# Two-layer graph network: layer 0's result turned by way of DRAM and VectorE, and the combine issued one projection sooner

### What is the reference?

```python
for l in range(2):
    m_left = einsum('bsh,oh->bso', h, W_left[l])
    m_right = einsum('bsh,oh->bso', h, W_right[l])
    u_left = einsum('bih,bjh->bij', h, m_left) / temper
    u_right = einsum('bih,bjh->bij', h, m_right) / temper
    u = u_left * adj_tri + u_left * diag_mask + u_right * swapaxes(adj_tri, 1, 2)
    delta_exp_u = exp(u) * adj
    attention = delta_exp_u / (sum(delta_exp_u, axis=2, keepdims=True) + 1e-10)
    h_lin = einsum('bsh,oh->bso', h, W_lin[l]) + b_lin[l]
    h = relu(_layer_norm(matmul(attention, h_lin), ln_a[l], ln_b[l]))
x = _layernorm(x + h)      # then the second network on the new x
```

### What was edited?

- Layer 0's result O of a group is stored tile by tile to a DRAM tensor, mid, as soon as each tile is scaled (one count of o_ready per tile instead of one per group).
- Eight loads bring it back in 32x32 blocks, four for tiles 0 and 1 and four for tiles 2 and 3; each half is loaded once its two stores have landed. SyncE issues the stores and six of the loads, ScalarE the other two. The blocks land in XB, which shares memory with the staging buffers for weights; two of the second network's first four weights are therefore loaded after the last turn.
- VectorE turns the blocks with three transposes into F, the tile that also takes x_t. ScalarE and VectorE then make the high and the low part from F instead of from PSUM. The twelve TensorE transposes and their three bank uses are gone.
- The three transposes stand on VectorE between the two maskings of the scores; the second exponential follows the high parts on ScalarE; the probabilities are split before the third and fourth H tile.
- The combine is issued after two projections instead of three, and VectorE scales all four tiles in one go.
- SyncE's next loads of x_t for group 0 come after the two turns, and the store of group 0's result after the loads of adj_t.

```diff
@@ -117,24 +117,24 @@
         self.next_x_in, self.next_a_in = sem("next_x_in"), sem("next_a_in")
         self.stored = [sem(f"stored{g}") for g in range(PAIR)]
         self.all_stored = (STEPS + 1) * 16
-def network0(nc, core, x, x_t, adj, adj_t, w_left, w_right, w_lin_t, b_lin, ln_a, ln_b, out):
+def network0(nc, core, x, x_t, adj, adj_t, w_left, w_right, w_lin_t, b_lin, ln_a, ln_b, mid, out):
+    LEAD = 2
+    BLOCK = 32
 
     def plan():
         order = []
         for k in range(INST):
             l, g = divmod(k, PAIR)
             pl, pg = divmod((k - 1) % INST, PAIR)
-            nl, ng = following(k)
-            order += [("N", l, g, i) for i in range(KC)]
+            order += [("N", l, g, i) for i in range(LEAD)]
             order += [("C", pl, pg, t) for t in range(GT)]
-            order += [("N", l, g, i) for i in range(KC, 2 * KC)]
-            order += [("H", l, g, t) for t in range(GT - 1)]
-            order += [("T", nl, ng, c) for c in range(KC)] if nl else []
-            order += [("H", l, g, GT - 1)]
+            order += [("N", l, g, i) for i in range(LEAD, 2 * KC)]
+            order += [("H", l, g, t) for t in range(GT)]
         return order
...
@@ -173,7 +173,10 @@
         scratch, scratch2 = sb("scratch", [P, 8]), sb("scratch2", [P, 4, GT])
 
 
-        raw = [sb(f"raw{i}", [P, KC, D]) for i in range(4)]
+        RAW = 4
+        staging = sb("staging", [P, RAW * KC * D])
+        raw = [staging[:, i * KC * D:(i + 1) * KC * D].rearrange("p (k h) -> p k h", k=KC) for i in range(RAW)]
+        XB = staging[:, 0:KC * GT * P].rearrange("p (h c n) -> p h c n", h=2, c=KC)
         stage = [r[:, :, :] for r in raw] + [o[:, 0:KC, :] for o in O]
 
         bank_full = sem("bank_full")
...
@@ -182,6 +185,7 @@
         xt_in, xt_lo = [sem(f"xt_in{c}") for c in range(KC)], sem("xt_lo")
         stored = core.stored
         ht_hi, n_hi = sem("ht_hi"), sem("n_hi")
+        y_out, xb_in, xt_made, t_lo = [sem(f"y_out{h}") for h in range(2)], sem("xb_in"), sem("xt_made"), sem("t_lo")
         u_full, u_masked, u_added = sem("u_full"), sem("u_masked"), sem("u_added")
         e_done, p_done, p_hi, p_lo = sem("e_done"), sem("p_done"), sem("p_hi"), sem("p_lo")
         hl_hi, hl_lo = sem("hl_hi"), sem("hl_lo")
...
@@ -194,6 +198,8 @@
 
         xg = x.rearrange("(g t p) d -> g p t d", p=P, t=GT)
         og = out.rearrange("(g t p) d -> g p t d", p=P, t=GT)
+        yg = mid.rearrange("(g t p) d -> g p t d", p=P, t=GT)
+        ybg = mid.rearrange("(g r i) (c q j) -> g q i c r j", r=GT * P // BLOCK, i=BLOCK, q=P // BLOCK, j=BLOCK)
         ag = adj.rearrange("(g t q) j i -> g q j t i", q=2, t=GT)
         atg = adj_t.rearrange("(g t q) i j -> g q i t j", q=2, t=GT)
         LEFT, RIGHT, LIN = range(3)
...
@@ -201,6 +207,16 @@
         mats = [(w[l], l, kind) for l in range(LAYERS) for kind, w in ((LEFT, w_left), (RIGHT, w_right), (LIN, w_lin_t))]
         HEAD_MATS = len(mats) // LAYERS
         WARM = 18
+        def load_blocks(engine, it, g, pair, part):
+            engine.wait_ge(y_out[pair], (it * PAIR + g + 1) * 32)
+            r = slice(pair * (2 * P // BLOCK), (pair + 1) * (2 * P // BLOCK))
+            for q in part:
+                rows = XB[q * BLOCK:(q + 1) * BLOCK, pair].rearrange("i c (r j) -> i c r j", j=BLOCK)
+                engine.dma_start(rows, ybg[g][q][:, :, r]).then_inc(xb_in, 16)
+        QUARTERS = P // BLOCK
 
         block = ctx.enter_context(nc.Block())
 
...
@@ -249,30 +265,40 @@
             blocks(AT[1], atg[1], a_in[1])
             for g in range(PAIR):
                 load_x(0, g)
-            for i in range(len(raw)):
-                sp.wait_ge(w_lo, (i + 1) * KC)
+            for i in range(2):
+                sp.wait_ge(w_lo, (i + 3) * KC)
                 next_weight(i)
+            def turn(it, g):
+                for t in range(GT):
+                    sp.wait_ge(o_ready, (it * PAIR + g) * GT + (t + 1))
+                    sp.dma_start(yg[g][:, t], O[g][:, t, :]).then_inc(y_out[t // 2], 16)
+                load_blocks(sp, it, g, 0, range(QUARTERS))
+                load_blocks(sp, it, g, 1, range(0, QUARTERS // 2))
 
             def step(it):
 
                 sp.wait_ge(a_free[0], it + 1)
                 blocks(A[0], ag[(it + 1) * PAIR], a_in[0])
-                for c in range(KC):
-                    sp.wait_ge(xt_lo, (it * PAIR + 1) * KC + c + 1)
-                    load_x_t(it + 1, 0, c)
                 sp.wait_ge(a_free[1], it + 1)
                 blocks(A[1], ag[(it + 1) * PAIR + 1], a_in[1])
+                turn(it, 0)
+                turn(it, 1)
 
                 sp.wait_ge(p_done, it * (2 * INST) + 2 * INST)
                 blocks(AT[0], atg[(it + 1) * PAIR], a_in[0])
-                sp.wait_ge(x_free[0], it + 1)
-                load_x(it + 1, 0)
+                for c in range(KC):
+                    sp.wait_ge(t_lo, (it * PAIR + 1) * KC + c + 1)
+                    load_x_t(it + 1, 0, c)
                 for c in range(KC):
                     sp.wait_ge(xt_lo, (it * PAIR + 2) * KC + c + 1)
                     load_x_t(it + 1, 1, c)
-                store(it, 0)
+                sp.wait_ge(x_free[0], it + 1)
+                load_x(it + 1, 0)
                 sp.wait_ge(p_done, it * (2 * INST) + 2 * INST + 2)
                 blocks(AT[1], atg[(it + 1) * PAIR + 1], a_in[1])
+                store(it, 0)
                 sp.wait_ge(x_free[1], it + 1)
                 load_x(it + 1, 1)
                 store(it, 1)
...
@@ -281,9 +307,13 @@
                 step(it)
             sp.wait_ge(a_free[0], STEPS)
             blocks(A[0], atg[0], core.next_a_in)
-            for i in range(len(raw), len(core.next_mats)):
-                sp.wait_ge(core.next_w_lo, i - len(raw) + 1)
+            for g in range(PAIR):
+                turn(STEPS - 1, g)
+            sp.wait_ge(xt_made, STEPS * PAIR * KC)
+            for i in range(2, RAW):
+                next_weight(i)
+            for i in range(RAW, len(core.next_mats)):
+                sp.wait_ge(core.next_w_lo, i - RAW + 1)
                 next_weight(i)
             sp.wait_ge(x_free[0], STEPS)
...
@@ -301,15 +331,6 @@
 
                 pe.wait_ge(drained, jobs.free(name, it))
                 return bank[jobs.bank_of[name]]
-            def head(it, l, g):
-                pe.wait_ge(o_ready, it * PAIR + g + 1)
-                for c in range(KC):
-                    ps = start(("T", l, g, c), it)
-                    for t in range(GT):
-                        last = pe.transpose(ps[:, t * P:(t + 1) * P], O[g][:, t, c * P:(c + 1) * P], ident[:, :])
-                    last.then_inc(bank_full, 1)
 
             def weight_ready(l, g, kind, k=KC - 1):
 
...
@@ -324,7 +345,7 @@
                         if l == 0:
                             pe.wait_ge(xt_lo, (it * PAIR + g) * KC + k + 1)
                         else:
-                            pe.wait_ge(drained, jobs.drained(("T", l, g, k), it))
+                            pe.wait_ge(t_lo, (it * PAIR + g) * KC + k + 1)
                     if c == 0:
                         weight_ready(l, g, side, k)
                     for j, (a, b) in enumerate(TERMS):
...
@@ -368,21 +389,18 @@
             def body(it, first=False, last=False):
                 for k in range(INST):
                     l, g = divmod(k, PAIR)
-                    nl, ng = following(k)
                     none_before = first and k == 0
-                    for i in range(KC):
-                        project_scores(it, l, g, i, GT if none_before and i == KC - 1 else 0)
+                    for i in range(LEAD):
+                        project_scores(it, l, g, i, GT if none_before and i == LEAD - 1 else 0)
                     if not none_before:
                         combine(it if k else it - 1, *divmod((k - 1) % INST, PAIR))
-                    for i in range(KC, 2 * KC):
+                    for i in range(LEAD, 2 * KC):
                         project_scores(it, l, g, i)
                     project(it, l, g, 0)
                     project(it, l, g, 1)
                     scores(it, l, g)
                     project(it, l, g, 2)
-                    if nl:
-                        head(it, nl, ng)
-                    project(it, l, g, 3, KC if last and k == INST - 1 else 0)
+                    project(it, l, g, 3, LEAD if last and k == INST - 1 else 0)
 
             body(0, first=True)
...
@@ -413,10 +431,10 @@
                 act.activation(HT[g][0][:, c, :], F[:, c, :], ACT.Copy).then_inc(ht_hi, 1)
 
             def split_t(it, l, g):
+                act.wait_ge(bank_full, jobs.done(("H", l - 1, g, GT - 1), it))
                 for c in range(KC):
-                    name = ("T", l, g, c)
-                    act.wait_ge(bank_full, jobs.done(name, it))
-                    act.activation(HT[g][0][:, c, :], bank[jobs.bank_of[name]][:, :], ACT.Relu).then_inc(ht_hi, 1)
```

(88 more changed lines are left out.)

### Where does the old version spend its time?

How to read it: one execution, slowest core, us unless ns; L and a number is a source line. 1 busy time by engine, 2 the same in 40 slices (tenths; PEclk the granted TensorE clock), 3 DMA queues, 4 the chain that set the end, 5 groups by cost and what they waited for, 6 DMA issues and landing times. The chain is left out here.

```text
span 1721.8 us, 31190 instructions
## 1 busy us (share of the span) xinstructions
PE 1680.1 (98%) x9758; PEld 1599.3 (93%) x9758; DVE 1307.8 (76%) x3062; ACT 723.4 (42%) x1654; POOL 933.5 (54%) x965
## 2 busy tenths in 40 slices
PE   9999999999999999999799999999999999999994
PEld 7989989999999999999699999999999999999994
DVE  5676775866767676775678887988888888888877
ACT  4243343334334333343344444544454454454442
POOL 5354454535435344444465756657566665656743
PEclk9999999999999999999899999999999999999997
DMA  8012120211202112120331130311303013130201
GB/s 264 12 62 62 41 83 3 76 43 40 82 3 82 40 58 61 40 62 26 86 82 20 56 62 19 79 18 55 61 25 87 4 55 61 37 79 2 72 1 37
DMA packets 167287, 91.94 MB, mean 53 GB/s; under 512 B 121664, under 2 KB 161088, under 8 KB 167232
## 3 DMA queue, kind: packets, MB, share of 16 engines
q1 hardware_dynamic: 167232, 91.25, 19.1%
HBM read 66.06 MB, written 25.17 MB: 53 GB/s over the span
## 5 line engine op out<-in xcount | busy, mean ns | idle before, releaser
L1005 PE MATMUL core_bank<-core_w,n_ht 128*128 128x384 f32 x3456 | 619.8, 336 | 2.8 <-DVE n_hb L1311 2.8
L1005 PEld LDWEIGHTS core_bank<-core_w,n_ht 128*128 128x128 f32 x3456 | 600.4, 188 | 3.1 <-DVE n_hb L1311 3.1
L331 PE MATMUL core_bank<-n_ht,core_w 128*128 128x512 f32 x1728 | 407.4, 392 | 1.1 <-DVE core_w L611 1.1
L331 PEld LDWEIGHTS core_bank<-n_ht,core_w 128*128 128x128 f32 x1728 | 325.2, 189 | 67.5 <-POOL n_ht L517 1.8
L1190 POOL TENSOR_TENSOR n_hl<-n_hb,n_hl 128x384 fp32r<-128x384 f32 x256 | 271.6, 1083 | 75.1 <-ACT n_hl L1108 75.1
L555 POOL TENSOR_TENSOR n_hl<-n_hb,n_hl 128x384 fp32r<-128x384 f32 x128 | 119.6, 945 | 207.2 <-ACT n_hl L441 207.2
L652 DVE TENSOR_TENSOR n_n<-core_bank,n_n 128x512 fp32r<-128x512 f32 x192 | 131.8, 688 | 113.2 <-ACT n_n L425 111.8
L354 PE MATMUL core_bank<-core_w,n_ht 128*128 128x384 f32 x1152 | 215.4, 337 | 0.0
L1108 ACT ACTIVATE n_hl<-n_hb 128x384 fp32r<-128x384 f32 x256 | 128.2, 521 | 203.7 <-DVE n_hb L1311 201.8
L425 ACT ACTIVATE n_n<-core_bank 128x512 fp32r<-128x512 f32 x192 | 114.3, 596 | 231.7 <-PE core_bank L331 231.7
L354 PEld LDWEIGHTS core_bank<-core_w,n_ht 128*128 128x128 f32 x1152 | 200.0, 188 | 2.5
(11 more groups left out here) (124 smaller groups left out, 2371.5 us busy)
## 6 DMA issues: line engine op xcount, KB each, us to landing
n_f<-in_x_t SPq DMA_DIRECT2D x48, 256.0 KB, 4.1
core_x<-in_x SPq DMA_DIRECT2D x16, 768.0 KB, 4.6
x<-core_o SPq DMA_DIRECT2D x16, 768.0 KB, 3.7
core_x<-x SPq DMA_DIRECT2D x16, 768.0 KB, 4.5
out<-core_o SPq DMA_DIRECT2D x16, 768.0 KB, 3.6
n_xb<-x SPq DMA_DIRECT2D x60, 192.0 KB, 4.0
core_a<-in_adj SPq DMA_DIRECT2D x32, 64.0 KB, 3.0
n_at<-in_adj_t SPq DMA_DIRECT2D x32, 64.0 KB, 3.0
```

The costliest lines, as they stand in the source:

```text
L331: last = pe.matmul(ps[:, :], lhsT=W[l][side][a][:, k, c * P:(c + 1) * P], rhs=HT[g][b][:, k, :], start=(k == 0 and j == 0), stop=(k == KC ...
L1005: last = pe.matmul(ps[:, 0:D], lhsT=HT[g][:, a, c, t * P:(t + 1) * P], rhs=W[l][m][b][:, c, :], start=(c == 0 and j == 0), stop=(c == KC - ...
```

### What were the times without the change?

| | |
|---|---|
| median of 3 runs | 1723.55 us (1722.16 to 1724.91) |
| the profiled execution | 1723.51 us, span 1721.8 us |
| TensorE (PE) busy | 1680.1 us, 98% |
| VectorE (DVE) busy | 1307.8 us, 76% |
| GpSimd (POOL) busy | 933.5 us, 54% |
| ScalarE (ACT) busy | 723.4 us, 42% |
| DMA packets | 167287, 91.94 MB |

### Did it help?

Change in run time: +1.4%.

The changed kernel takes 1747.58 us (1745.94 to 1750.2) against 1723.51 us before: a ratio of 1.0141, 95% interval 1.0123 to 1.0159. It is 24 us slower.

A forecast was written before the change was run, and what follows sets the result against it. TensorE, busy for 98% of the span, was taken to bound the kernel. 23.5 us removed, less 17.6 us of waits and about 1 us, left 5 us of gain: 1718 us, range 1702 to 1742.

The forecast's parts named there:

- The step that failed: TensorE's wait before layer 1's first projection in each turned group: 0.6 to 1.3 us, taken as 1.1.
- transposes removed: On TensorE, twelve layer-1 transposes per group vanish: 1.47 us in each of 16 groups, 23.5 us gained at most.
- cost of the 16 turns by way of DRAM: TensorE waits for layer 0's tiles returning through DRAM: 1.1 us per group, 17.6 us lost together.
- all the rest: The earlier combine costs 1 to 2 us once in the first step, hardly anything later; about 1 us in the sum.
- The chain to the first projection: From the combine's start: last block at 18.1 to 18.8 us, first split 21.4 to 22.1, TensorE's own work 20.8.
- The ends of the network: The earlier combine in the first step: 1 to 2 us lost once, as later probabilities have a microsecond to spare.
- The way to the other side: Stores and blocks collide with SyncE's surrounding loads, each group waits 2.7 us: 1745 us; slower by over 0.2% had 0.30.

### Why was the prediction wrong, and where the 24 us are?

The prediction was a gain of 5 us; the time came out 24 us longer, above its range.

**The main cause.** Layer 0's result comes back to VectorE too late. It makes one trip to DRAM and back per turned group, and that trip with what stands behind it is longer than the work that TensorE has beside it. From the start of one group's scores to the next, TensorE takes 25.01 us where nothing is turned. Over a turn it took 26.35 us before, so twelve transposes cost 1.34 us; now it takes 27.36 us, so a turn costs 2.35 us, and 1.0 us is lost in each of 16. With the same transposes and orders of work and as many loads, but the blocks taken early from other data, so that no load waits for a store (SyncE then issues all eight), the kernel took 1712.9 us: 34.7 us less than the changed kernel and 10.5 us less than the kernel before. Its turns took 404.1 us instead of 437.8. So the trip costs 2.1 us of the 2.35 us.

**The step that failed.** The prediction charged a turn with one wait only, the one in front of layer 1's first projection, and took 1.1 us for it. That wait is there: TensorE is idle for 1.13 us in the mean (0.64 to 1.74), and its first projection starts 1.30 us later than where nothing is turned. But the two projections behind it take 5.15 us instead of 4.12 us. These 1.03 us per turn, 16.5 us in all, stood in the prediction at nothing, without a reason. (1.3 of the 16.5 us lie in a single turn, whose granted clock fell to 0.73.) The sum, in us:

| term | predicted | measured |
|---|---|---|
| transposes removed | 23.5 gained | 21.5 gained |
| cost of the 16 turns by way of DRAM | 17.6 lost | 37.6 lost |
| all the rest | 1 lost | 7.9 lost |
| sum | 5 gained | 24 lost |

**The second and third low part beside GpSimd.** The prediction had the first low part on the path (0.6 us) and did not look at the other two. The first took 0.67 us, but the second and the third 1.22 us each, 32 of 48 in all, because both inputs now lie in SBUF and GpSimd worked at the same time; its additions went from 0.74 to 1.11 us in the same stretch. TensorE's first projection needs one low part for each three of its matmuls, so it had gaps of 0.16 to 0.18 us, and three matmuls took 0.93 instead of 0.7 us. With the low parts moved ahead of the second masking, where GpSimd is idle, they took 681 ns. The Trainium skill has this rule in "SBUF — State Buffer", section "Who interferes with whom": a VectorE instruction with two SBUF inputs contends with a GpSimd instruction that reads SBUF. Before, one input came from PSUM, and the same operation took 681 to 692 ns also where GpSimd worked beside it for over 0.5 us, so the trace agrees in both directions.

It is no independent loss, though: with the blocks early, the low parts were just as slow (1.22 us) and cost TensorE nothing, since they were done before it needed them. And with them mended alone, the kernel took 1746.0 us, because the probabilities then came later: the projections gained 19.2 us in the 16 turns and the combine lost 15.4 us.

**The chain to the first projection: right in kind, its total near by luck.** The prediction put the last block at 18.1 to 18.8 us after the combine's start and the first low part at 21.4 to 22.1 us. In the mean of the 15 turns behind the first one, whose combine came early, they were there at 18.9 and 22.1 us, and TensorE, which starts the first projection at 20.9 us where nothing is turned (predicted 20.8), started it at 22.2 us. The parts were off in both directions: the second tile was scaled at 8.9 instead of 8.6 us, its store took 2.0 us where 2.3 to 3 us had been estimated, and the loads 8.0 us from the first issue to the last landing, where 7.2 us was taken from the second network's loads of the same packets in half as many transfers. An issue of 96 KB took 0.65 us in the median, more than half of the 1.08 us of 192 KB, and six stood in a row on SyncE. The share of the DMA engines was 1.0 to 1.6 from 477 to 481 us of one turn (packets are counted where they start, so it can exceed 1). That more issuers would not have helped much is argued from this and was not tried. The Trainium skill says in "Trainium Kernel Development and Optimization", section "Key Constraints", that transfers issued from SyncE's and ScalarE's queues run on the same 16 DMA engines, and that a second issuer saves only issue time; the trace is in line with it, as the packets of both queues share one stretch of that turn (64% and 17% of the 16 engines' time from 474.4 to 483 us).

**The term removed: right, but a little large.** TensorE sets the time. One stretch of transposes lasts 1.47 us, but the interval over it was only 1.34 us longer than one without, so 21.5 us were to be had in all, not 23.5.

**The ends of the network: underrated.** The prediction put about 1 us there; it was 2.7 us to the first scores, 2.6 us to the second ones, 0.9 us over the intervals without a turn and 1.7 us from the last scores to the end.

- The 2.6 us are the sooner combine's. TensorE waits 2.3 us behind the first combine for VectorE's low part of a projection, and its granted clock is 0.69 and then 0.50 from 44 to 48 us. The kernel before with nothing but the sooner combine has the same 2.6 us; the changed kernel with the combine put back behind three projections has none of them (26.6 us, as before).
- The 2.7 us are not explained. The kernel before with the sooner combine has 1.95 us of them, and the changed kernel with the combine put back 1.6 us. In all of these TensorE waits 1.6 to 1.9 us for a weight's low part, against 0.5 us before. There is one trace of each, and what made that part late was not isolated.
- At the hand-over to the second network TensorE waits 10.6 instead of 7.9 us. It does so with the blocks early too (10.9 us), but not with the sooner combine alone (7.6 us). So it comes with the rest of the change and not with the late blocks; which part makes it is open.

The sooner combine alone gives 1724.9 us (ratio 1.0012, 1.0002 to 1.0021). It is not the reason for the loss: put back to three projections, with the turn through DRAM kept, the kernel took 1786.1 us.

**The way to the other side was named, but for another reason.** The prediction's slower case, 1745 us, asked for 2.7 us of waiting per turn because stores and blocks collide with SyncE's other loads. The size was nearly right, since a turn cost 2.35 us, but the trace does not show these collisions as the cause. The first group of a step, whose stores meet four loads of adjacency and a store of x, has turns of 27.65 us, the second 27.07 us. Yet, again without the first turn, store and loads take nearly the same in both (2.1 and 8.0 us against 2.0 and 8.1 us); what differs is that VectorE scales the second tile 0.55 us later. Why it does was not looked into, and the collisions were not tested by themselves.

### What carries over to other kernels?

When work is moved from the busiest engine to a path through DRAM, lay the whole chain against the busiest engine's work beside it, up to the last piece that this engine needs and not only to the first: here the first projection began 1.3 us late and the low parts behind the first cost another 1.0 us, which turned 1.3 us saved per group into 1.0 us lost. Time such a chain from rows of its own form, as twice as many half-sized transfers are not the same as the large ones, and put a margin on it, for the excess is paid in each pass. A test that feeds the same instructions with data that is there early tells a wait for the trip from the cost of the added work in one run.

### What did the runs show of the hardware?

- A VectorE operation on 128x512 with two inputs in SBUF took 1.22 us beside GpSimd's additions (32 of 48) and 681 ns with GpSimd idle; GpSimd's own additions went from 0.74 to 1.11 us. The first one of each turn, which had begun 0.16 us before GpSimd's addition, took 0.67 us. With one input in PSUM, the operation took 681 to 692 ns beside GpSimd.
- Waits of 3.1 us on TensorE were followed by a granted clock of 0.50 for some 2 us or more, at 650 us of the run with the later combine. After the longest such wait in the changed kernel, 1.7 us, it stayed at 1.00; in one turn of the 16, the longest (28.9 us), it went down to 0.73 over 4 us, after a wait of 1.4 us, and after the wait of 2.0 us in the run with the sooner combine alone to 0.54 over 2 us. A wait can thus cost more than itself.
